# Moving the transposition of x1 out of part two: VectorE block transposes in part one, and a new order of steps in part two

## The chip, the cores and the metric

The kernel runs on one core of one Trainium2 chip. The time is device microseconds of one execution (us); the figure of a kernel is the median of its runs. Less is better.

## The reference, cut to what matters

One post-norm decoder layer on x of 4 x 2048 x 512 in full precision (fp32): causal self-attention with one head, cross-attention with 16 heads over 154 context rows, then a mixture of 8 small experts, with a layer norm behind each.

```
x = layernorm(x + self_attention(x))                  # part one: this is x1
x = layernorm(x + cross_attention(context, query=x))  # part two: q = x1 @ Wq.T, 16 heads of 32; this is x2
x = layernorm(x + mixture(x))                         # part two: gate, top 2 of 8 experts, Wv
```

## The kernel before

Two functions run one behind the other, each with its own program for every engine: TensorE (PE), VectorE (DVE), ScalarE (ACT), GpSimd (POOL) and SyncE (SP, which only issues transfers). Products are made in three passes from numbers split in two (`product`, L53 to L58): a tile t is kept as t_hi (rounded, written by ACT) and t_lo (the rest, a subtraction on DVE). An engine takes its instructions strictly in the order written, and waits on semaphores.

**Part one**, `attention_part` (L111), goes over 4 batches of 16 row tiles of 128 x 512. For tile i the steps are scores, softmax, turning the weights (pT), the product with v (pv), then `out` (L620: residual, moments) and `x1` (L633: the norm, in place in `res`). POOL computes 1/sqrt between the two, stores the tile in `x1_d` (L388) and loads the residual of a later tile (L379).

**Part two**, `post_part` (L642), goes over 16 groups of T = 4 row tiles. Four groups are in work at once: one loop body ("QAMF", run 13 times) does the queries Q of group i+3, attention A of i+2, output product, norm and gate M of i+1, mixture F of i. The order within the body is the table `SCHEDULE` (L665) of 8 lines, one for each step of heads k; every engine runs its own share of the same table in that order. Its step names:

- `x1T.t`: PE turns row tile t of x1 (4 transposes of 128 x 128 into a PSUM bank p_trp, L1052), ACT writes x1T_hi from it (L1169), DVE x1T_lo (L1260). `xq.c`: the query product; `qe.c`: ACT copies it out (L1217), and frees the scores of that chunk.
- `scores.k`: PE (L1085), then DVE adds the mask and takes maxima (L1279), and its `shift` (L1282) releases `exps.k` on ACT (L1199; halves k.0 and k.1). `norm.k`: DVE inverts the sums (L1288), POOL widens them.
- `pT.k.0`, `pT.k.1`, `pT.k.2`: PE turns the weights (L1098, L1102), ACT copies (L1185, L1188). `inv`, `pv`, `om`, `oT`: the heads' output and its scaling and split.
- `wo.t`, `wa.t`, `x2.t`: output product (PE), residual and moments (DVE, L1301 first), norm (ACT, L1207). `x2T`, `hT`: PE turns x2 and the hidden layer (L1052), split by ACT (L1169) and DVE (L1260). `gate`, `ga`, `moments`, `tanh`, `silu`, `ranks`, `weigh`: the gating. `yv`, `yw`: the mixture's products; `ye` (ACT, L1223), `ys`, `y` (DVE): its end.

PSUM sets waits of two rings: the transposes (`x1T`, `pT`, `x2T`, `hT`, `inv`) take the two banks p_trp by turns, the products (`xq`, `pv`, `wo`, `gate`, `yv`) the two banks p_mmp. A step on PE waits until whoever read the last but one step of its ring is done: for p_trp that is DVE's lo for x1T, x2T and hT, and ACT's copy for pT and inv.

SP loads the four row tiles of a group as one transfer of 1024 KB (`load_x1`, L894), once the scores of the group before are under way, besides residual tiles (L898), keys (L903, L904) and values (L909, L910).

## Time and profile before

| | us |
|---|---|
| median of 3 runs | 2782.22 (2781.67 to 2793.65) |
| the profiled execution | 2779.43 |
| its span, on which all rows below lie | 2777.9 |
| part one | 0 to about 1305 |
| part two | about 1305 to 2778 |
| one loop body of part two | 85.4 on average (10 in 854.4) |
| PE / DVE / ACT / POOL busy in those 854.4 | 797.1 / 528.9 / 568.4 / 326.0 |

Busy shares tell how much an engine has to do, not what waits for what. An idle time in brackets behind a row of the timeline is that of the engine just before the row, with what ended it. A matmul's row shows its length in the pipeline; what it costs in a stream is the distance between starts.

### The profile page before, as it was taken

The page shows a single profiled execution, that of the slowest core. Times are in us where ns is not written, and L with a number is a line of the kernel's source. Part 1 is how long each engine was busy: PE and PEld are TensorE (multiplying, and loading weights), DVE is VectorE, ACT ScalarE, POOL GpSimd, SP SyncE. Part 2 cuts the span into 40 slices and gives each one's busy share as a digit, 9 for nine tenths or more (in the row PEclk, how much of TensorE's full clock was granted, in tenths as well). Part 3 has the DMA queues.
Part 4 walks back from the last instruction along what each step waited for, and adds up shares of the span by engine and source line. Part 5 has one row for each costly group of instructions (what it writes and reads, how often), then busy time and mean ns, then how long its engine had stood idle before and what let it go on. Part 6 is the DMA issues. An engine that isn't in the chain of part 4 may idle for free.

```text
span 2777.9 us, 46482 instructions
## 1 busy us (share of the span) xinstructions
PE 2567.4 (92%) x14504; PEld 2035.0 (73%) x14504; DVE 1334.2 (48%) x4703; ACT 1232.0 (44%) x3555; POOL 664.6 (24%) x1142
## 2 busy tenths in 40 slices
PE   8999999999999999997679999999999999999986
PEld 4788878888878888885456777777777677776765
DVE  1433344333433343333346655666566665666654
ACT  1321232212322222221566666666766666766641
POOL 2110001100110011101123333334433343333432
PEclk9999999999999999998789999999999999999998
DMA  3210012000210021003011111111111111101100
GB/s 139 99 46 31 23 53 70 31 23 31 73 42 31 23 70 41 32 27 113 24 44 45 49 47 40 46 55 51 44 49 40 52 55 48 51 31 55 40 24 31
DMA packets 59861, 133.44 MB, mean 48 GB/s; under 512 B 7586, under 2 KB 10787, under 8 KB 59684
## 3 DMA queue, kind: packets, MB, share of 16 engines
q1 hardware_dynamic: 43172, 77.01, 9.0%
q0 software_dynamic: 16512, 54.38, 5.6%
q8 instruction: 73, 1.20, 0.2%
q14 instruction: 104, 0.85, 0.1%
HBM read 93.78 MB, written 37.59 MB: 47 GB/s over the span
## 4 chain that ended last, share of the span: by engine, by line
PE 29%; DVE 10%; ACT 8%; issue 5%; POOL 1%; DMA 0%; DVEq 0%; SPq 0%; ACTq 0%; POOLq 0%
PE p_mmp L56 6%; PE p_mmp L58 6%; PE p_mmp L57 6%; ACT post_probs L1199 5%; PE p_trp L1052 3%; DVE post_probs L1279 2%; PE p_trp L1098 2%; PE p_scores L1085 2%; PE p_mmp L1122 2%; PE p_mmp L1120 2%; ACT post_hT_hi L1169 1%; DVE post_x1T_lo L1260 1%; DVE post_x L1301 1%; DVE post_hT_lo L1260 1%; ACT post_pT L1185 1%
## 5 line engine op out<-in xcount | busy, mean ns | idle before, releaser
L1199 ACT ACTIVATE post_probs<-post_probs,post_shift 128x154 f32<-128x154 f32 x1024 | 418.6, 412 | 113.0 <-DVE post_shift L1282 104.9
L538 ACT ACTIVATE attn_pT_hi<-a_trp 128x512 fp32r<-128x512 f32 (+3 forms) x160 | 85.0, 532 | 549.0 <-PE a_trp L465 549.0
L1279 DVE CUSTOM_DVE_ANT_0 post_probs<-p_scores,post_mask_row 128x154 f32<-128x154 f32 x1024 | 253.6, 313 | 57.1 <-PE p_scores L1085 52.4
L56 PE MATMUL scores<-attn_xT_hi,attn_qT_lo 128*128 128x512 f32 (+3 forms) x640 | 230.2, 360 | 7.5 <-issue 5.0
L58 PE MATMUL scores<-attn_xT_hi,attn_qT_hi 128*128 128x512 f32 (+3 forms) x640 | 230.5, 360 | 0.0
L57 PE MATMUL scores<-attn_xT_lo,attn_qT_hi 128*128 128x512 f32 (+3 forms) x640 | 230.1, 360 | 0.0
L56 PE MATMUL a_mmp<-attn_v_hi,attn_pT_lo 128*128 128x512 f32 x544 | 222.6, 409 | 1.8 <-DVE attn_pT_lo L605 1.8
L58 PE MATMUL a_mmp<-attn_v_hi,attn_pT_hi 128*128 128x512 f32 x544 | 213.3, 392 | 0.0
L57 PE MATMUL a_mmp<-attn_v_lo,attn_pT_hi 128*128 128x512 f32 x544 | 212.2, 390 | 0.0
L613 DVE CUSTOM_DVE_ANT_0 attn_probs<-scores,attn_alibi 128x512 f32<-128x512 f32 (+3 forms) x160 | 97.9, 612 | 225.0 <-PE scores L58 222.1
L1199 ACT ACTIVATION_READ_ACCUMULATOR post_probs<-post_probs,post_shift 128x1 f32 x1024 | 192.5, 188 | 0.0
L1098 PEld LDWEIGHTS p_trp<-ident,post_probs 128*128 128x128 f32 x1024 | 120.4, 142 | 57.5 <-issue 28.4
L605 DVE TENSOR_TENSOR attn_pT_lo<-a_trp,attn_pT_hi 128x512 fp32r<-128x512 f32 (+3 forms) x160 | 97.0, 607 | 128.0 <-ACT attn_pT_hi L538 126.8
L1052 PE MATMUL p_trp<-ident,post_x 128*128 128x128 f32 x512 | 87.5, 297 | 69.4 <-DVE post_x1T_lo L1260 34.2
L1098 PE MATMUL p_trp<-ident,post_probs 128*128 128x128 f32 x1024 | 136.4, 274 | 15.1 <-DVE post_x1T_lo L1260 14.2
L388 POOL DMA_DIRECT2D x<-attn_res x64 | 37.5, 586 | 469.1 <-DVE attn_res L635 450.7
L56 PEld LDWEIGHTS scores<-attn_xT_hi,attn_qT_lo 128*128 128x128 f32 x640 | 121.3, 189 | 26.0 <-issue 8.6
L1185 ACT ACTIVATE post_pT<-p_trp 128x512 f32<-128x512 f32 x256 | 135.3, 578 | 2.5 <-PE p_trp L1098 2.5
L1288 DVE RECIPROCAL post_inv_sum<-post_row_sum 128x8 f32<-128x8 f32 x128 | 25.5, 199 | 226.2 <-ACT post_probs L1199 185.7
L57 PEld LDWEIGHTS scores<-attn_xT_lo,attn_qT_hi 128*128 128x128 f32 x640 | 121.3, 190 | 17.3
L58 PEld LDWEIGHTS scores<-attn_xT_hi,attn_qT_hi 128*128 128x128 f32 x640 | 121.4, 190 | 15.6
L980 POOL TENSOR_TENSOR post_inv_wide<-post_inv_sum,post_ones 128x256 f32<-128x256 f32 x128 | 77.8, 608 | 224.2 <-DVE post_inv_sum L1288 224.2
(229 smaller groups left out, 6415.8 us busy)
## 6 DMA issues: line engine op xcount, KB each, us to landing
attn_x_in<-xT_tiles_in SPq DMA_DIRECT2D x64, 256.0 KB, 2.7
attn_res<-x_rows_in POOLq DMA_DIRECT2D x64, 256.0 KB, 2.9
x<-attn_res POOLq DMA_DIRECT2D x64, 256.0 KB, 2.4
post_x<-x SPq DMA_DIRECT2D x16, 1024.0 KB, 5.2
post_x_res<-x SPq DMA_DIRECT2D x64, 256.0 KB, 2.6
result<-post_y POOLq DMA_DIRECT2D x64, 256.0 KB, 2.4
post_kT<-ctx_kT SPq DMA_DIRECT2D x16, 308.0 KB, 3.5
post_vm<-ctx_vm SPq DMA_DIRECT2D x16, 256.0 KB, 2.9
```

What stands on the lines that cost most here:

```text
L56: pe.matmul(out, ll, rh, start=start, stop=False, skip_group_check=skip)
L57: pe.matmul(out, lh, rl, start=False, stop=False, skip_group_check=skip)
L58: return pe.matmul(out, lh, rh, start=False, stop=stop, skip_group_check=skip)
L538: act.activation(pT[m % 2][0][:, 0:w], trp[bank_of("tr", kind, key)][:, 0:w], ACT.Copy) \
L605: dve.tensor_tensor(pT_lo[:, 0:w], trp[k][:, 0:w], pT_hi[:, 0:w].bitcast(F32), ALU.subtract).then_inc(tr_free[k], 1)
L613: dve.tensor_tensor_reduce(probs[i % 2][:, start:start + w], scores[k][:, 0:w], bias[:, at:at + w], 1.0, CUT, ALU.add, ALU.max, chunk_max[ ...
L980: pool.tensor_tensor(inv_wide[:, t % 4], sums.unsqueeze(3).broadcast_to(wide), ones[:].unsqueeze(2).unsqueeze(3).broadcast_to(wide), ALU.m ...
L1052: last = pe.transpose(out[:, c * P:(c + 1) * P], src[:, c * P:(c + 1) * P], ident[:])
L1098: last = pe.transpose(out[:, r * P:(r + 1) * P], probs[at % 2][:, 4 * k + r, 0:P], ident[:])
L1185: act.activation(pT[:, 0:4, t * P:(t + 1) * P], trp[k][:].rearrange("p (r n) -> p r n", r=4), ACT.Copy).then_inc(tr_free[k], 1)
L1199: act.activation(head, head, ACT.Exp, bias=shift[:, at % 2, j:j + 1], scale=float(DH) ** -0.5, accum_out=row_sum[:, at % 2, j:j + 1]).then ...
L1279: dve.tensor_tensor_reduce(probs[n % 2][:, j, :], scores[:, j % 4, at:at + CTX], mask_row[:], 1.0, CUT, ALU.add, ALU.max, row_max[:, j:j + ...
```

## The change

What it does, in five points.

1. Part one: after `x1`, a new step `xt` on DVE turns each tile by 32 x 32 blocks (one STREAM_TRANSPOSE, 128 x 512, fp32) into `x1T_out`; POOL stores it as a second copy of x1 in `x1T_d`, in runs of 128 numbers (512 B). POOL waits for `xt` before it loads over the tile.
2. Part two: the 32-row pieces are loaded from `x1T_d` to their place by four transfers of 256 KB for each group (`load_x1T`), so that x1 lies turned in SBUF. The 16 transposes of a group on PE are gone, with their use of p_trp.
3. The step `x1T.t` is now ACT from SBUF to SBUF (x1T_hi), then DVE from SBUF to SBUF (x1T_lo); PE waits once, before `xq.0`.
4. `SCHEDULE` is written in a new order, and SP follows it too, by new steps `res`, `keys`, `rows`, `values`.
5. On POOL the widening of the weights' ends in `norm` stands ahead of the wait for the inverted sums.

```diff
@@ attention_part, the order of steps, and DVE
+        def turn(i):
+            return [step("xt", i)] * (i >= 0)
-                steps += weighted(i - 1, ([step("exps", i), *splits, step("q", i + 1)], turned, [], vs[1]))
+                steps += weighted(i - 1, ([step("exps", i), *splits, step("q", i + 1), *turn(i - 2)],
+                                          turned, [], vs[1]))
...
+                    elif what == "xt":
+                        dve.wait_ge(x1_ready, b * NT + i + 1)
+                        dve.wait_ge(x1T_stored[i % 2], 16 * (b * (NT // 2) + i // 2) + 16)
+                        dve.transpose(x1T_out[i % 2][:].rearrange("p j c n -> p c j n"),
+                                      r[:].rearrange("p (c j n) -> p c j n", c=C, j=4)).then_inc(x1t_ready, 1)
@@ attention_part, POOL
+                        if i > 1:
+                            pool.wait_ge(x1t_ready, b * NT + i - 1)
...
+                    for j in [i - 2] * (i > 1) + [i - 1] * (i == NT):
+                        pool.wait_ge(x1t_ready, b * NT + j + 1)
+                        pool.sem_inc(passed, 1)
+                        group = x1T_d[bass.ds(b * (NT // 4) + j // 4, 1), :, j % 4]
+                        pool.dma_start(group.rearrange("g j p n -> p (g j) n"),
+                                       x1T_out[j % 2][:].rearrange("p j c n -> p j (c n)")).then_inc(x1T_stored[j % 2], 16)
@@ post_part, one line of SCHEDULE of eight, and the rings
-        pT.2.0 pT.2.1 yv.0 norm.3 hT.0 pT.2.2 x2.2 scores.4 x1T.3 yw.0 ye.0 xq.0 x2.3 exps.4.0 qe.0 exps.4.1 split.1
+        pT.2.0 pT.2.1 yv.0 norm.3 res.1 pT.2.2 x2.2 hT.0 scores.4 x2T.0 yw.0 ye.0 x2.3 exps.4.0 exps.4.1 x1T.0 split.1
...
-    TRANSPOSES = ("x1T", "pT", "x2T", "hT", "inv")
-    SPLIT = ("x1T", "x2T", "hT")
+    TRANSPOSES = ("pT", "x2T", "hT", "inv")
+    SPLIT = ("x2T", "hT")
@@ post_part, SP
-            def load_x1(g):
-                sp.dma_start(x1[:], x1_d[bass.ds(g * T, T)].rearrange("t p n -> p t n")).then_inc(x1_in, 16)
+            def load_x1T(g):
+                tiles = x1T_d[bass.ds(g, 1)].rearrange("g j t (a k) n -> j k (g t a) n", a=4)
+                for j in range(4):
+                    sp.dma_start(x1[Q * j:Q * j + Q].rearrange("k t a c n -> k (t a) (c n)"), tiles[j]).then_inc(x1T_in, 16)
...
+                    elif what == "keys" and q is not None:
+                        sp.wait_ge(s_out, a * NH + NH)
+                        load_keys(q)
+                    elif what == "rows" and q is not None and more:
+                        sp.wait_ge(x1T_ready, q * T + T)
+                        load_x1T(q + 1)
@@ post_part, POOL: the second instruction of norm now stands first
+                        pool.wait_ge(exp_done, g * (EXPS * NH) + EXPS * (t + 1))
+                        pool.tensor_tensor(probs_end[k][:, :, 0:CREM], probs[k][:, :, P:CTX],
...
                         pool.wait_ge(inv_ready, g * NH + t + 1)
@@ post_part, PE
-                    if what == "x1T":
-                        if at == 0:
-                            pe.wait_ge(x1_in, 16 * (q + 1))
-                        turn(x1[:, at, :], C, what, at)
-                    elif what == "xq":
-                        if at == 0:
-                            tr_out("x1T", T - 2)
-                            tr_out("x1T", T - 1)
+                    if what == "xq":
+                        if at == 0:
+                            pe.wait_ge(x1T_ready, q * T + T)
@@ post_part, ACT
-                        high(x1T[0][:, :, at * P:(at + 1) * P], C, what, at)
+                        if at == 0:
+                            act.wait_ge(x1T_in, 64 * (q + 1))
+                            if kind != "Q":
+                                act.wait_ge(q_out, q * C)
+                        act.activation(x1T[0][:, :, at * P:(at + 1) * P].rearrange("p c (a n) -> p a c n", a=4),
+                                       x1[:, at], ACT.Copy).then_inc(x1T_hi_ready, 1)
@@ post_part, DVE
-                        low(x1T[1][:, :, at * P:(at + 1) * P], x1T[0][:, :, at * P:(at + 1) * P], C, what, at)
+                        dve.wait_ge(x1T_hi_ready, q * T + at + 1)
+                        x1T_high, x1T_low = (h[:, :, at * P:(at + 1) * P].rearrange("p c (a n) -> p a c n", a=4) for h in x1T)
+                        dve.tensor_tensor(x1T_low, x1[:, at], x1T_high.bitcast(F32), ALU.subtract).then_inc(x1T_ready, 1)
```

Three places of the loop body, in the order in which the instructions stand. The first is DVE behind the masked scores 2, at the turn from the table's first line to its second. Before, `x1T.0` (x1T_lo) stands between the shift and the first addition of `wa.0`:

```order
L1282 TENSOR_SCALAR post_shift<-post_row_max 128x8
L868 ISA
L1260 TENSOR_TENSOR post_x1T_lo<-p_trp,post_x1T_hi 128x4x128
L1266 ISA
L1300 ISA
L1301 TENSOR_TENSOR post_x<-p_mmp,post_x_res 128x512
```

Now (the change numbers its lines anew: L1308 is the shift, L1327 the addition):

```order
L1307 REGISTER_ALU
L1308 TENSOR_SCALAR post_shift<-post_row_max 128x8
L1292 ISA
L1326 ISA
L1327 TENSOR_TENSOR post_x<-p_mmp,post_x_res 128x512
```

The subtraction has left this stretch; so have those of `x1T.1` and `x1T.2` in the table's second line.

The second place is ACT in the table's third line. Before, behind the two copies of `pT.2` stands `hT.0`, and `x2.2` comes later:

```order
L1185 ACTIVATE post_pT<-p_trp 128x4x128
L1168 REGISTER_ALU
L1169 ACTIVATE post_hT_hi<-p_trp 128x384
L1181 REGISTER_ALU
L1188 ACTIVATE post_pT<-p_trp 128x256
L1206 REGISTER_ALU
L1207 ACTIVATE post_x<-post_x,post_offset_a,post_rstd_a 128x512
```

Now (L1206 and L1209 are the copies of pT, L1228 is the norm of x2, L1190 the hi of hT and x2T):

```order
L1206 ACTIVATE post_pT<-p_trp 128x4x128
L1202 REGISTER_ALU
L1209 ACTIVATE post_pT<-p_trp 128x256
L1227 REGISTER_ALU
L1228 ACTIVATE post_x<-post_x,post_offset_a,post_rstd_a 128x512
L1189 REGISTER_ALU
L1190 ACTIVATE post_hT_hi<-p_trp 128x384
L1189 REGISTER_ALU
L1190 ACTIVATE post_x2T_hi<-p_trp 128x512
```

`x2.2` has moved ahead of `hT.0`, and `x2T.0` has come up from the next line.

The third is ACT at the turn from the table's fifth line to its sixth, behind `ye.2`. Before, exps 6 are followed at once by the copies of `pT.5`:

```order
L1223 ACTIVATE post_y<-p_mmp 128x512
L873 REGISTER_ALU
L1196 REGISTER_ALU
L1199 ACTIVATE post_probs,post_row_sum<-post_probs,post_shift 128x154 x8
L1181 REGISTER_ALU
L1185 ACTIVATE post_pT<-p_trp 128x4x128
```

Now (L1249 is ye, L1220 the exponentials, L1239 x1T_hi):

```order
L1249 ACTIVATE post_y<-p_mmp 128x512
L897 REGISTER_ALU
L1217 REGISTER_ALU
L1220 ACTIVATE post_probs,post_row_sum<-post_probs,post_shift 128x154 x8
L1239 ACTIVATE post_x1T_hi<-post_x 128x4x4x32 x2
L1202 REGISTER_ALU
L1206 ACTIVATE post_pT<-p_trp 128x4x128
```

Two x1T_hi stand between them now; one stands so ahead of the copies of `pT.3` and one ahead of those of `pT.4`.

## Rows read from the trace of the kernel before

**Rows 1.** The page: busy time, share and instructions of each engine.

```profile
PE 2567.4 (92%) x14504; PEld 2035.0 (73%) x14504; DVE 1334.2 (48%) x4703; ACT 1232.0 (44%) x3555; POOL 664.6 (24%) x1142
```

**Rows 2.** Stretches: length, busy of PE, PEld, DVE, ACT, POOL; clock; DMA.

```profile
1661.40:1747.70 86.30, 80.66 (x539) 61.87 (x535) 52.89 (x226) 56.77 (x187) 32.60 (x54) 0.98 0.14 48
1747.70:1832.50 84.80, 79.16 (x540) 60.70 (x536) 52.91 (x226) 56.91 (x188) 32.63 (x54) 1.00 0.15 48
...
1661.40:2515.80 854.40, 797.09 (x5292) 611.47 (x5288) 528.92 (x2251) 568.41 (x1862) 325.99 (x531) 0.99 0.15 48
```

**Rows 3.** PE's waits in ten loop bodies, 1661.4 to 2515.8: total, times, longest.

```profile
PE p_trp L1052 <- DVE post_x1T_lo L1260: 25.3, 10, 2.5
PE p_trp L1098 <- DVE post_x1T_lo L1260: 10.9, 10, 1.7
PE p_mmp L56 <- DVE post_x1T_lo L1260: 7.9, 10, 0.8
PE p_trp L1052 <- ACT post_pT L1185: 5.5, 10, 0.6
```

**Rows 4.** Timeline of PE: start, length; four transposes, then the next product.

```profile
1900.26 0.66 PE L1052 MATMUL p_trp<-ident,post_x 128*128 128x128 f32 x4
1900.67 0.48 PE L56 MATMUL p_mmp<-post_w_hi,post_hT_lo 128*128 128x512 f32 x1
```

**Rows 5.** Timeline of all engines, lines one and two of the table.

```profile
1928.41 0.20 DVE L1288 RECIPROCAL post_inv_sum<-post_row_sum 128x8 f32<-128x8 f32 x1 [3.23 <-issue]
...
1936.02 0.69 DVE L1260 TENSOR_TENSOR post_x1T_lo<-p_trp,post_x1T_hi 128x512 fp32r<-128x512 f32 x1
...
1943.59 0.68 DVE L1260 TENSOR_TENSOR post_x1T_lo<-p_trp,post_x1T_hi 128x512 fp32r<-128x512 f32 x1
...
1946.90 0.68 DVE L1301 TENSOR_TENSOR post_x<-p_mmp,post_x_res 128x512 f32<-128x512 f32 x1
...
1948.10 1.06 PE L1120 MATMUL p_mmp<-post_pT,post_vm 128*32 128x512 f32 x8
```

**Rows 6.** Timeline of all engines, lines four and five of the table.

```profile
1965.87 0.42 DVE L1260 TENSOR_TENSOR post_hT_lo<-p_trp,post_hT_hi 128x256 fp32r<-128x256 f32 x1 [0.75 <-ACT post_hT_hi L1169]
...
1966.82 0.48 PE L56 MATMUL p_mmp<-post_w_hi,post_hT_lo 128*128 128x512 f32 x1
...
1968.53 0.60 PE L1109 MATMUL p_trp<-ident,post_inv_wide 128*128 128x128 f32 x4
1968.61 0.69 DVE L1260 TENSOR_TENSOR post_x2T_lo<-p_trp,post_x2T_hi 128x512 fp32r<-128x512 f32 x1
...
1973.26 0.62 ACT L1204 ACTIVATE post_oT_hi<-post_attended 128x512 fp32r<-128x512 f32 x1
...
1973.78 1.06 ACT L1185 ACTIVATE post_pT<-p_trp 128x512 f32<-128x512 f32 x2
...
1974.66 0.49 PE L1052 MATMUL p_trp<-ident,post_hid 128*128 128x128 f32 x3
```

**Rows 7.** Timeline of ACT: the norm of x2 (`x2`), and a copy of queries (`qe`).

```profile
1954.87 0.82 ACT L1207 ACTIVATE post_x<-post_x,post_offset_a,post_rstd_a 128x512 f32<-128x512 f32 x1
...
1998.12 0.60 ACT L1217 ACTIVATE post_qT<-p_mmp 128x512 f32<-128x512 f32 x1 [3.20 <-PE p_mmp L58]
```

**Rows 8.** Lines of part one: ns shortest/median/longest, first and last start.

```profile
L515 ACT ACTIVATE attn_xT_hi<-attn_x_in x64: 613/617/633, 61.4 to 1086.9; 128x512 fp32r<-128x512 f32 x64
...
L635 DVE TENSOR_SCALAR attn_res<-attn_res,attn_moments,attn_rstd x64: 536/539/549, 108.0 to 1298.7; 128x512 f32<-128x512 f32 x64
```

**Rows 9.** PE's waits in part one, 60 to 1282: total, times, longest.

```profile
PE a_mmp L56 <- DVE attn_res L625: 11.8, 8, 1.9
```

**Rows 10.** DMA issues: KB each, median us from issue to landing.

```profile
post_x<-x SPq DMA_DIRECT2D x16, 1024.0 KB, 5.2
```

**Rows 11.** Timeline at the turn from part one to part two.

```profile
1304.88 0.37 SPq L895 DMA_DIRECT2D post_x<-x  x1
...
1317.62 0.77 PE L56 MATMUL p_mmp<-post_x1T_hi,post_wq_lo 128*128 128x512 f32 x1 [1.46 <-DVE post_x1T_lo L1260]
```

98 lines of the change are left out of this document (49 added, 49 removed), and 6 rows, old and new, of the table STAGE.

## The prediction

> **What bounds the kernel now.** I read the page's busy shares first: PE is busy for 92% of the span, no other engine for more than 48% [rows 1]. So time goes only where PE gets less to do or waits less. Then the stretches by loop body of part two, where PE's share of work is cut: ten bodies take 854.4 us, 85.4 each, and PE is idle in them for 854.4 - 797.1 = 57.3 us, 5.7 each [rows 2]. Then PE's waits in those ten bodies, the view that decides: three of them are for x1T_lo on DVE, 25.3 + 10.9 + 7.9 = 44.1 us, 4.4 in each body, and every one comes once per body [rows 3]. The reader should see there that a step which PE itself has begun (the transposition) is waited for by PE, because DVE gets to its subtraction late. ACT and DVE are busy for 57 and 53 of 85 us: neither is a bound by its share, but both work in order, so where a step stands in their order can hold PE up.
>
> **What part two loses.** The four transposes of a tile take 1900.67 - 1900.26 = 0.41 us of PE's stream [rows 4]; four tiles make 1.6 us per body. The waits for x1T_lo are 4.4 us per body [rows 3]. The clock adds something: a body at granted clock 1.00 takes 84.8 us, one at 0.98 takes 86.3, and the mean of 85.4 lies between [rows 2]; the one wait of 2.5 us is the longest that goes. If nothing else came late, a body would fall from 85.4 to 84.8 - 1.6 - 4.4 = 78.8 us. I do not believe that, because of what is late next. I walk the new order through one body with the durations of the old trace.
>
> *Lines one and two of the table.* PE comes to pv.0 earlier by three transpositions and two waits: 3 x 0.41 + 2.5 + 1.1 = 4.8 us. But pv.0 takes the bank that wo.2 filled, and so needs the first addition of wa.2 on DVE. DVE runs nearly without a gap from its first instruction of the body (1928.41, behind 3.2 us that its own loop turn costs it) to that addition at 1946.90 [rows 5]. The change takes three subtractions out of this stretch; each holds DVE for 0.6 us, from one start to the next, in all 1.8. The addition then starts at about 1945.1 and ends at 1945.8, and PE can start pv.0 at 1946.0 instead of 1948.10 [rows 5]. So these lines gain 2.1 us, not 4.8; the waits on PE change their name, from x1T_lo to wa.0 and wa.2 (L1301), and one for ACT's copy of pT.1.
>
> *Lines three to seven, where ACT is late.* The unit here is the way from yw on PE to hT of the next line: yw starts at 1966.82 and ends at 1968.53, then ACT copies y, copies inverse, does eight exponentials, splits oT (at 1973.26) and copies pT.4 from 1973.78, the two in 1.06; PE starts hT.2 at 1974.66 [rows 6]. hT.2 needs the bank of the first copy, free at 1974.31: the slack was 0.35 us. The new order puts x1T_hi on ACT ahead of these copies. From SBUF it should take what the same form takes in part one, 0.62 us [rows 8]. Hence new waits of PE:
> - line three: x2.2 (0.82 [rows 7]) now stands ahead of hT.0 on ACT; yw.0 waits 0.8 for it.
> - lines three to four: pT.3.1 takes the bank of x2T.0, and x2T_lo ends 3.0 us after hT_lo (1966.29 to 1969.30 [rows 6]), since the masked scores stand between. PE covers 1.7 (yw) and 0.4 (half of pT.3): a wait of 0.9.
> - line four: x1T_hi.0, then x1T_lo.0 ahead of ga.0 and hT_lo.1 on DVE: 0.25 and 0.7.
> - line five: one x1T_hi, 0.6 against a slack of 0.35 at the first copy and less at the second: 0.65, and 0.15 for hT_lo.
> - line six: two x1T_hi, 1.2 us: 0.75 + 0.15 + 0.15.
> - line seven: scores.0 now follows xq.0 directly and needs qe.0, 0.60 on ACT [rows 7] with 0.5 of hand-overs; pT.6.2 covers 0.3: 0.8.
>
> Together 5.3 us. What goes in the same lines: one transposition (0.4), the wait of xq.0 for x1T_lo (0.8 [rows 3]), one of 0.55 for ACT's copy of pT [rows 3] and two small ones (0.35 together): 2.1. These lines lose 3.2 us. The last line stands as before.
>
> One body: 84.8 - 2.1 + 3.2 = 85.9, and 0.2 for what is left of slow clock: 86.0 against 85.4. Thirteen bodies: **+7 us**, with an uncertainty of 1.5 us each, since the walk adds six waits each smaller than 1 us. The short bodies ahead and behind I put at nothing, within 3 us: there PE has idle time anyway.
>
> **What part one pays.** 64 block transposes on DVE. No row shows one. The nearest is a one-input pass over the same 128 x 512 in SBUF, 0.54 us [rows 8]; the other end is twice that, if the form ran at half its rate. I take 0.6, because it too is one pass. They lie beside PE's work: DVE is idle for most of part one. PE waits there for DVE's `out` eight times, 11.8 us in all [rows 9], at the short tiles that begin a batch; xt stands ahead of such an `out` where it can add its own length. Eight times 0.3 is **+2.5 us**, between 0 and 8 x 1.1 = 9; a gain is excluded, since nothing is taken from part one. POOL's extra transfers and its wait for xt come one tile later than the store of the same tile, and are covered by a tile's products.
>
> The Trainium skill bears on this price: the page "VectorE: DVE Perf Modes", section on the three transpose paths, states 311 ns for a 128 x 128 bf16 tile on VectorE. By that page four of them would be 1.24 us, an estimate, and part one would pay some 8 x 1.0 = 8 us; the row above gives half of that, and no run here shows the form in fp32.
>
> **The turn between the parts.** Part two's first transfer is issued at 1304.88 and its first query product starts at 1317.62 [rows 11]. Now the last xt and two more stores come ahead of the turn: +3 us. Then the group's 1 MB comes in four times as many pieces; it took 5.2 us in one transfer [rows 10], it is at least that now, and four times that, 21, is the other end. I take 8. Behind it ACT and DVE need four times 0.62 and one 0.69, 3.2 us, where 7.5 lay between the landing (1304.88 + 5.2) and that product before. That is +3 + 3 - 4, and the small tables that ACT waits for first are queued behind three more issues, +1: **+3 us**, from 0 to +14.
>
> In the loop the same transfer has time: it starts when x1T_lo.3 is done, some 10 us before scores.0, for a group that is used a body later. But the keys of the next group stand behind it on SP's queue, and scores.0 needs them. With 8 us they are in time, just.
>
> The Trainium skill, "DMA: Bandwidth & Descriptors", specifications, names 512 B as the least size at which a transfer runs at line rate, and these runs are exactly 512 B. By that rule the load stays near its 5.2 us and the keys are never late; no row here shows a 512 B run.
>
> **Sum.** On the profiled execution, 2779.4: +7 + 2.5 + 3 = 2792. The median of the runs shown is 2782.2, 2.8 above it. I forecast **2794 us**, 0.4% above the median.
>
> **Rivals.**
> A. *The waits stay gone.* ACT and DVE have idle time of about 28 and 32 us per body; if their new steps fall into it, the 5.3 us of new waits in lines three to seven are half or less. Each us per body is 13 us. With half of them, a body takes 86.0 - 2.7 = 83.3 and the kernel 2794 - 35 = 2759; with none, 80.7 and 2725. For it: every wait of my list is small, and one hand-over estimated 0.2 us too long, six times over, makes 1.2 us per body. Against it: the slack of 0.35 us at hT.2 is read, not guessed. Chance 0.30.
> B. *The load is late, the slower side.* Mechanism: four transfers of 512 B runs ahead of the keys on one queue. It decides from 10 us of load on: every us more delays scores.0 by one us, 13 in all. With 13 us, 2794 + 39 = 2833; at 21 us it would be 2794 + 143. For it: the count of pieces is four times that of before. Against: the DMA share is 0.14 [rows 2]. Chance 0.10.
> C. *Part one is not idle enough.* If a transpose takes 1.1 us or more and stands on the way of `out` in the first quarter of each batch, 16 tiles x 1.1 = 18 us instead of 2.5: 2810. Chance 0.12.
> The walk as written: 0.48.
>
> **How the numbers follow.** The walk's own range is 2794 +/- 20 (1.5 us x 13). The range of 8 in 10 reaches into A down to 2730 and into B up to 2830. About 0.5% (14 us) is what a measurement of this kernel tells from no change. Faster by more than that (below 2768): most of A and a tenth of the walk, 0.30. Slower (above 2796): a third of the walk, B and C nearly whole, 0.35. Within: the rest, 0.35.
>
> **What would show it.** In the profile of the changed kernel: waits of PE p_mmp for DVE L1327 (the addition) in lines one and two, of PE p_trp for ACT's copies (L1206) and for x2T_lo, each once per body, and none for x1T_lo; a body of 85 to 87 us at a clock of 0.99 to 1.00; x1T_hi at 0.62 us; STREAM_TRANSPOSE near 0.6; the load's landing under 10 us. A body below 83 us means that the walk's waits are not there, and A holds. Waits of scores for the keys' transfer mean B; waits of a_mmp for `out` of more than 20 us in part one mean C.

## The result, and the profile after

The changed kernel takes 2767.04 us, the median of 5 runs (2761.23 to 2769.32), against 2785.25 for the kernel before in 5 runs (2781.67 to 2793.65): a ratio of 0.9929, with a 95% interval of 0.9908 to 0.9950. It is 0.7% faster. The prediction was 2794 with the sign of a slight loss; the range of 2730 to 2830 holds the time.

The profiled execution took 2768.37 us, with a span of 2766.5, against a span of 2777.9 before. The page's line of engines after, to be read against [rows 1]:

```profile
PE 2542.2 (92%) x14248; PEld 1994.0 (72%) x14248; DVE 1380.5 (50%) x4767; ACT 1230.6 (44%) x3555; POOL 726.0 (26%) x1208
```

PE has 256 matmuls fewer, DVE 64 instructions more, POOL 66 more. Ten loop bodies, 1660.14 to 2503.00, and two single ones, in the columns of [rows 2]:

```profile
1660.14:2503.00 842.86, 787.65 (x5132) 588.34 (x5127) 532.36 (x2251) 567.73 (x1861) 333.24 (x531) 1.00 0.19 49
1660.14:1744.42 84.28, 78.77 (x523) 58.82 (x519) 53.25 (x226) 56.77 (x187) 33.32 (x54) 1.00 0.19 49
1829.00:1913.04 84.04, 78.77 (x524) 58.85 (x520) 53.26 (x226) 56.78 (x188) 33.34 (x54) 1.00 0.19 49
```

A body takes 84.3 us instead of 85.4, and the granted clock is 1.00 in all of them, where 5 of the 13 bodies before stood at 0.98. PE's waits in these ten bodies (total, times, longest), against [rows 3]:

```profile
PE p_mmp L1141 <- DVE post_x L1327: 14.2, 10, 1.4
PE p_trp L1078 <- DVE post_hT_lo L1286: 8.2, 20, 0.6
PE p_mmp L56 <- DVE post_hT_lo L1286: 7.0, 20, 0.4
PE p_scores L1106 <- ACTq L1245: 5.9, 10, 0.6
PE p_trp L1078 <- ACT post_pT L1206: 5.0, 10, 0.5
PE p_trp L1119 <- DVE post_x2T_lo L1286: 4.8, 10, 0.5
PE p_trp L1123 <- ACT post_pT L1206: 4.4, 20, 0.2
PE p_mmp L56 <- DVE post_x L1327: 3.0, 7, 0.7
```

The sum is 52.5 us in ten bodies, hardly less than the 55.5 of before, which are the four rows of [rows 3] and these two:

```profile
PE p_trp L1052 <- DVE post_hT_lo L1260: 3.5, 20, 0.2
PE p_trp L1102 <- ACT post_pT L1185: 2.4, 10, 0.3
```

What changed is the names and the sizes: the waits for x1T_lo (44.1 us) are gone, and in their place stand eight kinds of wait, none longer than 1.4 us.

Where the 11.4 us of the span lie. The columns are cut at the same events in both traces: first and last store of x1, first query product, first and fourteenth tanh.

| stretch | before | after | difference | predicted |
|---|---|---|---|---|
| to the first store of x1 | 109.29 | 111.43 | +2.1 | 0 |
| first to last store of x1 | 1190.68 | 1191.11 | +0.4 | +2.5 |
| turn: last store to first query product | 17.65 | 23.48 | +5.8 | +3 |
| short bodies, to the first tanh | 174.87 | 166.83 | -8.0 | 0 |
| 13 bodies | 1108.17 | 1094.78 | -13.4 | +7 |
| the rest | 177.24 | 178.87 | +1.6 | 0 |

The first row is not the change's doing: a kernel whose part one was that of before had its first store at 112.1 (k2_table_after below). The second cannot be read to a microsecond: of the eleven kernels with the changed part one five take 1187 to 1188 us from the first to the last store and six 1191 to 1193, and the five lack a fall of the clock early in part one that the others have (here at 392 us). The rows "turn" and "short bodies" must be taken together, as is shown under k7_tables_first.

### The profile page after: what moved, and what is told of

Its sections match the earlier page's. It is cut to its first block, busy times and chain, and to the rows that moved or that the text cites. A ratio compares the mean times of both kernels' runs of the same rounds, so it can differ in the third digit from the quotient of the medians.

```text
span 2766.5 us, 46504 instructions
## 1 busy us (share of the span) xinstructions
PE 2542.2 (92%) x14248; PEld 1994.0 (72%) x14248; DVE 1380.5 (50%) x4767; ACT 1230.6 (44%) x3555; POOL 726.0 (26%) x1208
## 4 chain that ended last, share of the span: by engine, by line
PE 19%; ACT 13%; DVE 12%; issue 7%; POOL 1%; DMA 1%; DVEq 0%; ACTq 0%; SPq 0%; POOLq 0%
ACT post_probs L1220 8%; PE p_mmp L56 4%; PE p_mmp L58 4%; PE p_mmp L57 4%; DVE post_probs L1305 3%; PE p_scores L1106 1%; PE p_mmp L1143 1%; PE p_mmp L1141 1%; PE p_trp L1119 1%; DVE post_x L1327 1%; ACT post_y L1249 1%; DVE post_hT_lo L1286 1%; ACT post_x1T_hi L1239 1%; PE p_trp L1078 1%; DVE post_stats L1412 1%
## 5 line engine op out<-in xcount | busy, mean ns | idle before, releaser
L1220 ACT ACTIVATE post_probs<-post_probs,post_shift 128x154 f32<-128x154 f32 x1024 | 418.6, 412 | 157.6 <-DVE post_shift L1308 152.3
L1220 ACT ACTIVATION_READ_ACCUMULATOR post_probs<-post_probs,post_shift 128x1 f32 x1024 | 192.7, 188 | 0.0
L1206 ACT ACTIVATE post_pT<-p_trp 128x512 f32<-128x512 f32 x256 | 135.6, 580 | 2.3 <-PE p_trp L1119 2.3
L56 PE MATMUL p_mmp<-post_x1T_hi,post_wq_lo 128*128 128x512 f32 x256 | 108.7, 425 | 27.6 <-DVE post_x1T_lo L1456 27.6
L393 POOL TENSOR_TENSOR attn_spread<-attn_moments,attn_eps 128x1 f32<-128x1 f32 x64 | 12.0, 187 | 459.5 <-DVE attn_moments L647 459.5
L538 ACT ACTIVATE attn_v_hi<-a_mmp 128x512 fp32r<-128x512 f32 x64 | 38.3, 599 | 207.9 <-PE a_mmp L58 203.8
```

What stands on the lines that cost most here:

```text
L56: pe.matmul(out, ll, rh, start=start, stop=False, skip_group_check=skip)
L538: act.activation(v[0][:, i, :], mmp[bank_of("mm", kind, key)][:], ACT.Copy).then_inc(v_hi, 1)
L1206: act.activation(pT[:, 0:4, t * P:(t + 1) * P], trp[k][:].rearrange("p (r n) -> p r n", r=4), ACT.Copy).then_inc(tr_free[k], 1)
L1220: act.activation(head, head, ACT.Exp, bias=shift[:, at % 2, j:j + 1], scale=float(DH) ** -0.5, accum_out=row_sum[:, at % 2, j:j + 1]).then ...
```

## The experiments

Theory 1 at the start: the way of transposing gains (no step of PE that DVE must finish), and the new places of the steps cost. Its rival: the new places are what gains. Twelve kernels were run; for each the ratio to the kernel before, run beside it, is given with its 95% interval.

### The way without the places, and the places without the way

**k1_table_before**: the changed kernel with the old table (SP's new steps added to it). Its edit, one line of eight:

```diff
-        pT.1.0 pT.1.1 wo.2 norm.2 res.0 weigh pT.1.2 x2.0 scores.3 wa.2 wo.3 ...
+        pT.1.0 pT.1.1 wo.2 norm.2 res.0 weigh x1T.1 pT.1.2 x2.0 scores.3 x1T.2 wa.2 wo.3 ...
```

> The changed kernel with the table of the kernel before: x1T.0 to x1T.3, xq.0, hT.0, the gate and x2T steps stand where they stood, but x1T is still a copy on ACT and a subtraction on DVE from the loaded blocks. Theory 1 (the way of transposing is what helps: PE no longer has a step that DVE must finish): DVE still has three subtractions in lines one and two, but nothing of them waits for PE, so pv.0 starts some 0.8 us earlier than before; the wait of xq.0 (0.8) and four transposes (1.6, of which 0.4 behind pv.0) go, and ACT's later lines are as light as before. That is a body of 82.5 to 83.5 us and a kernel of about 2750. Rival (the places are what helps: x1T out of the lines where DVE is full): the body stays at 84.5 to 85.4 and the kernel at 2775 to 2785, slower than the changed kernel.

Measured: 2789.28 us, ratio 1.0012 (1.0004 to 1.0021). The whole gain is gone. PE's three largest waits in ten bodies, and the line of those bodies:

```profile
PE p_mmp L1141 <- DVE post_x L1327: 31.1, 10, 3.1
PE p_mmp L56 <- DVE post_x1T_lo L1456: 11.8, 10, 1.2
PE p_mmp L56 <- DVE post_x L1327: 9.0, 10, 1.4
...
1667.57:2525.17 857.60, 792.42 (x5132) 598.78 (x5128) 531.36 (x2251) 564.91 (x1862) 327.19 (x531) 0.98 0.19 48
```

pv.0 starts 28.42 us into a body, 0.87 earlier than before (29.29). The number is the expected one, but by luck, since the reason is another. DVE's steps at the start of line one, from the inverse of the sums to the end of `ranks`, take 5.0 us in the kernel before (4.8 to 5.7 in the bodies from the second on) and 4.1 in this one and in the changed kernel. From there to pv.0 it is 14.49 us before and 14.28 here, only 0.2 less. In the kernel before DVE stands still in `ranks` between two operations that follow each other, here 0.70 us (the numbers in brackets); the same two operations in k1_table_before have 0.03 between them:

```profile
1759.03 0.19 DVE L1344 TENSOR_TENSOR post_s<-post_both 128x32 f32<-128x32 f32 x1
1759.92 0.19 DVE L1345 TENSOR_REDUCE post_s_max<-post_s 128x4 f32<-128x32 f32 x1 [0.70 <-DVE post_s L1344]
...
1764.21 0.19 DVE L1370 TENSOR_TENSOR post_s<-post_both 128x32 f32<-128x32 f32 x1
1764.44 0.19 DVE L1371 TENSOR_REDUCE post_s_max<-post_s 128x4 f32<-128x32 f32 x1
```

The gap is there in every body from the second on (0.54 to 1.46 us) in the three kernels with the old part one (before, k2, k11), and in none of the eleven with the new one, k3_part_one with its old part two among them. So it goes with part one's program, and not with how x1 is turned in part two; why, no run shows. The other 0.23 us of the 0.93 go with POOL's new order: `ranks` without the gap takes 4.31 in k3_part_one and k4_pool_before, which have the old one.

In this kernel xq.0 still waits for x1T_lo.3 (1.2), since that subtraction stands behind the masked scores on DVE in that place, however x1 was turned; and the waits of line two are now one of 3.1 us, behind which the clock falls in every body (0.96 in 2, 0.98 in 11 of 13). The part of theory 1 that said the places cost is wrong. So is its claim that a gain comes as soon as none of the subtractions waits for PE and ACT.

**k2_table_after**: the kernel before with the new table, PE transposing at the new places.

```diff
-        pT.3.0 pT.3.1 yv.1 norm.4 ys.0 hT.1 pT.3.2 scores.5 x2T.0 ... om.1 oT.1
+        pT.3.0 pT.3.1 gate.0 norm.4 ga.0 ys.0 yv.1 pT.3.2 hT.1 scores.5 x2T.1 ... om.1 oT.1 x1T.1
```

> The kernel before with the table of the changed kernel: PE transposes x1 as before, but at the new places (x1T.0 to x1T.3 at the ends of lines three to five, xq.0 in line seven, hT.0 behind x2.2, gate.0 early). Theory 1 (the way helps, the places cost): lines one and two gain as in the changed kernel (pv.0 near 26.4 us into the body instead of 29.3), but four transposes of 0.41 us and their handing over from ACT to DVE stand in lines where ACT is late: a body of 85.5 to 87.5 us, kernel 2785 to 2810. Rival (the places help): a body of 84.3 to 85, kernel 2768 to 2780.

Measured: 2981.82 us, ratio 1.0710 (1.0695 to 1.0725), far outside both. PE's largest wait in ten bodies, and their line:

```profile
PE p_trp L1098 <- DVE post_x1T_lo L1260: 108.0, 30, 4.7
...
1698.16:2699.17 1001.01, 846.85 (x5291) 650.28 (x5287) 526.48 (x2251) 569.05 (x1861) 326.71 (x531) 0.94 0.13 41
```

Three times in a body the transposition at a line's end fills a bank that the next line's pT needs, and x1T_hi on ACT stands behind eight exponentials: 3.6 us each time on average. Lines one and two gain as expected: from the end of `ranks` to pv.0 it is 12.46 us here and in the changed kernel, against 14.49 before, which is what three subtractions of 0.68 take. So neither half of the change gains anything alone. The new places are only to be had because PE and its two banks no longer take part; and taking part no longer is worth nothing in the old places. The two have no separate shares of the 18 us.

### Part one and POOL

**k3_part_one**: part one as changed, part two as before.

```diff
-        attention_part(nc, xT, rest, ..., a["slope"], x1)
+        attention_part(nc, xT, rest, ..., a["slope"], x1, x1T)   # the changed function; x1T is stored, not read
```

> Part one of the changed kernel (64 block transposes on DVE, 64 more stores, POOL's extra waits) with part two of the kernel before, which does not read what they store: this is what part one pays by itself. The trace of the changed kernel shows the last store of x1 2.57 us later than before, 2.1 of it ahead of the first store at 109 us and 0.06 per batch behind that. Theory 1: the transposes cost 0.4 to 0.6 us in all, the 2.1 belong to how the first loads land and come and go, and the turn adds 3 (last transpose and two stores), so 2786 to 2791. Rival C (part one has no room): more than 10 us, 2795 or more.

Measured: 2794.13 us, ratio 1.0034 (1.0022 to 1.0045): 8 us more than before, not 10 and not 2. First to last store take 1192.2 us, against 1192.1 in k2_table_after with the old part one: the transposes cost nothing that can be seen beside the spread of some 4 us, and rival C falls (PE's waits for `out` are 11.7 us). The turn takes 20.55 us instead of 17.65: +2.9, for the last transpose and two stores. The profiled execution was one of the two slowest of nine (2800.82). Some 10 us of it stand in the thirteen bodies, 86.0 each instead of 85.2, though their code is that of before. What differs is PE's waits: 0.3 to 0.6 us at pT.1.1 and 2.75 at x1T.2, where before has 0.8 to 1.75 and 2.52; and the clock is at 0.98 or below in 12 of 13 bodies. The wait at pT.1.1 is shorter since the gap in DVE's `ranks` is not there. PE then waits the longer at x1T.2, and the dips of the clock behind that wait (below) cost more than the gap did: the bodies at 0.98 take 86.0 here and 86.2 before, but there are more of them.

**k4_pool_before**: the changed kernel with POOL's `norm` in its old order.

```diff
-  wait exp_done; probs_end (probs_ready); wait inv_ready; inv_wide (inv_spread)
+  wait inv_ready; inv_wide (inv_spread); probs_end (probs_ready)
```

> The changed kernel with POOL's two operations of a norm step in the order of the kernel before (the spread of the inverse sums ahead of the copy of the last 26 columns). Theory 1: in the loop PE does not wait for either (the trace shows no wait on them in the ten bodies), so the time is that of the changed kernel within 3 us, 2764 to 2770; in the short bodies the copy comes 0.6 us later, and PE's waits there grow by some 0.5 us each time it stands behind it. Rival: the copy of the last columns is what released pT.k.2 early, and eight steps of 0.6 us per body come back in part, 1 us or more per body, 2780 or more.

Measured: 2767.80 us, ratio 0.9935 (0.9922 to 0.9948), as the changed kernel. The short bodies take 1.7 us more (168.52 against 166.83), but that is not POOL's order: k7_tables_first and k5_weigh_later, which have the new one, take 168.85 and 168.82. In the loop DVE's `ranks` take 4.31 us instead of 4.08, and bodies 84.28 instead of 84.21. Point five of the change is worth nothing that these runs show in the time.

### What still holds PE up in the changed kernel

**k6_copies_early**: the four copies x1T_hi on ACT get a step of their own, `x1H`, in line one; DVE's subtractions stay.

```diff
-  ... scores.2 values wo.0 gate_exp exps.2.0 wa.0 ...
+  ... scores.2 values wo.0 gate_exp x1H.0 x1H.1 x1H.2 x1H.3 exps.2.0 wa.0 ...
-                    elif what == "x1T":      # on ACT
+                    elif what == "x1H":
```

> The changed kernel with the four ACT copies of x1T_hi moved: all four behind gate_exp in line one, where ACT waits 4.4 us for the shift of the masked scores; the subtractions on DVE stay where they are. Theory 3 (the copies in lines four to six made the new waits there): hT.1, hT.2 and hT.3 are no longer held up by them; that gives back 0.4 us in line four, 0.5 in line five and 0.7 in line six, some 1.3 to 1.6 us per body, for nothing in line one: body 82.7 to 83, kernel 2747 to 2750. Rival (the waits there are DVE's: the subtractions stand ahead of hT_lo): less than 0.5 us per body, 2761 or more.

Measured: 2721.09 us, ratio 0.9776 (0.9762 to 0.9789): 46 us faster than the changed kernel (43 by the two ratios), where 18 were expected. One body and the waits that are left in ten:

```profile
1887.78:1969.05 81.27, 77.77 (x524) 59.11 (x520) 53.28 (x226) 56.68 (x188) 33.02 (x54) 1.00 0.20 51
...
PE p_mmp L1141 <- DVE post_x L1327: 14.2, 10, 1.4
PE p_scores L1106 <- ACTq L1245: 5.9, 10, 0.6
PE p_trp L1119 <- DVE post_x2T_lo L1286: 4.8, 10, 0.5
```

By PE's starts against the same body of the changed kernel nothing moves up to yv.1 in line four; then PE is 0.87 us earlier at the end of line four, 1.88 at that of line five, 2.74 at that of line six, and 2.8 from there on. The expectation had added up only the waits that the list shows, 1.3 to 1.6 us. The rest was in the gaps of 0.1 to 0.3 us ahead of rows such as these, of line five and the start of line six of the changed kernel (before, the first starts 0.68 us behind the start of the last chunk of yv, and the second 0.33 behind the first; here 0.96 and 0.58):

```profile
2050.89 0.55 PE L1078 MATMUL p_trp<-ident,post_hid 128*128 128x128 f32 x3
2051.47 0.41 PE L1123 MATMUL p_trp<-ident,post_probs_end 128*128 128x128 f32 x2
2053.15 0.66 PE L1078 MATMUL p_trp<-ident,post_x 128*128 128x128 f32 x4 [0.54 <-DVE post_hT_lo L1286]
2061.39 0.52 PE L1078 MATMUL p_trp<-ident,post_hid 128*128 128x128 f32 x3 [0.50 <-ACT post_pT L1206]
```

Only two of these four rows show a wait, but all four are late.

The edit moved more than ACT's copies, though, and the run does not say which part is worth what. In the changed kernel x1T_lo.1 on DVE starts as its copy ends, beside a subtraction of POOL, and takes 1.36 us; DVE gets to hT_lo 0.7 us after its copy on ACT is done, and that is the wait of 0.54 above. With the copies early DVE subtracts 1.8 us ahead of that subtraction of POOL (which starts at 2020.37), in 0.69 us, and hT_lo follows its copy at once (first three rows the changed kernel, the others k6_copies_early):

```profile
2049.93 1.27 POOL L1014 TENSOR_TENSOR post_oT_lo<-post_attended,post_oT_hi 128x512 fp32r<-128x512 f32 x1 [2.67 <-ACT post_oT_hi L1225]
2050.39 1.36 DVE L1456 TENSOR_TENSOR post_x1T_lo<-post_x,post_x1T_hi 128x512 fp32r<-128x512 f32 x1 [2.52 <-ACT post_x1T_hi L1239]
2052.67 0.42 DVE L1286 TENSOR_TENSOR post_hT_lo<-p_trp,post_hT_hi 128x256 fp32r<-128x256 f32 x1
...
2018.54 0.69 DVE L1456 TENSOR_TENSOR post_x1T_lo<-post_x,post_x1T_hi 128x512 fp32r<-128x512 f32 x1 [0.22 <-DVE post_attended L1320]
2022.11 0.43 DVE L1286 TENSOR_TENSOR post_hT_lo<-p_trp,post_hT_hi 128x256 fp32r<-128x256 f32 x1 [1.09 <-ACT post_hT_hi L1190]
```

x1T_lo.1 takes 1.36 us in every body of the changed kernel and 0.69 in every one of this; x1T_lo.2 takes 0.85 and 0.68. So the rival, that DVE's subtractions make part of the waits, is not excluded: their places in the table stayed, but not their times and lengths.

13 bodies at 2.76 make 36 us. The short bodies are 5.7 us shorter (161.16 against 166.83). The rest is the start, without the early fall of the clock, and the turn.

**k5_weigh_later**: the changed kernel, one step moved.

```diff
-        ... norm.2 res.0 weigh pT.1.2 x2.0 scores.3 wa.2 wo.3 ...
+        ... norm.2 res.0 pT.1.2 x2.0 scores.3 wa.2 weigh wo.3 ...
```

> The changed kernel with one step moved: weigh (nine operations of DVE, some 3.5 us from the first to the last) stands behind wa.2 in line two instead of ahead of the masked scores. Theory 2 (in lines one and two DVE's order sets PE's time, by what stands ahead of the addition of wa.2): the addition comes over 1.4 us earlier, pv.0 waits no more (1.42 us in each body now), and nothing else is late, since hT.0 needs weigh only 5 us later: body 84.3 to 82.9, kernel 2767 - 13 x 1.4 = 2749. Rival (another chain is as late, ACT's inverse or the probabilities): the wait moves to it and the body stays above 84, kernel 2762 to 2767.

Measured: 2772.59 us, ratio 0.9964 (0.9950 to 0.9978), 5.5 us slower than the changed kernel. The wait of pv.0 is gone, and the one behind it is as long, in nine bodies:

```profile
PE p_mmp L56 <- DVE post_x L1327: 15.3, 15, 1.5
```

weigh now stands ahead of wa.3, whose bank yv.0 takes.

**k9_weigh_in_gap**: k6_copies_early, with weigh behind om.0.

```diff
-        ... res.0 weigh pT.1.2 ... wa.3 exps.3.1 om.0 oT.0
+        ... res.0 pT.1.2 ... wa.3 exps.3.1 om.0 weigh oT.0
```

> The changed kernel with the copies of x1T_hi early (as in k6_copies_early) and weigh behind om.0, where DVE has idled for 3.7 us in every body; ahead of wa.3, where k5_weigh_later put it, it only held up the next addition. Theory 2, as mended (lines one and two are DVE's, and a step moved out of them must go where DVE is idle): the wait of pv.0 (1.43) goes and nothing takes its place but at most 0.4 us at hT.0, which needs weigh: body 80.1 to 80.5, 12 to 17 us off the 2721 of k6_copies_early, 2704 to 2709. Rival (hT.0 or the next stage waits for all of it): 2718 or more.

Measured: 2730.30 us, ratio 0.9804 (0.9790 to 0.9818), 9 us slower than k6_copies_early (8 by the ratios). The rival: hT.0 waits for all of it.

```profile
PE p_trp L1078 <- DVE post_hid L1405: 20.4, 10, 2.1
```

And weigh itself has become longer, by an operation of POOL beside it (timeline; a row of POOL, then one of DVE):

```profile
1920.84 1.29 POOL L1014 TENSOR_TENSOR post_oT_lo<-post_attended,post_oT_hi 128x512 fp32r<-128x512 f32 x1
1920.93 1.25 DVE L1398 TENSOR_TENSOR post_weight<-post_rank,post_den 128x32 f32<-128x32 f32 x1
```

L1398 takes 0.19 us in its old place.

**k12_addition_first**: k6_copies_early, with the addition of wa.2 ahead of the masked scores and its statistics (`ws.2`) behind them.

```diff
-        ... x2.0 scores.3 wa.2 wo.3 ...
+        ... x2.0 wa.2 scores.3 ws.2 wo.3 ...
```

> As k6_copies_early, with one addition of DVE moved: that of wa.2 (0.69 us), which frees the bank that pv.0 takes, stands ahead of the masked scores of line two; its statistics stay behind them. Theory 2: the bank is free some 2 us earlier and the wait of pv.0 (1.43 us) goes; the masked scores, and with them the exponentials, come 0.7 us later, which pT.2.1 may show again with up to 0.6 us: body 80.0 to 80.7 instead of 81.45, kernel 2701 to 2712. Rival (the masked scores are on the same path, and what PE does not wait at pv.0 it waits at pT.2): body 81.2 or more, 2717 or more.

Measured: 2725.34 us, ratio 0.9785 (0.9771 to 0.9798), no gain over the 0.9776 of k6_copies_early. pv.0 waits no more, and pT.2.1 waits 1.43 us instead:

```profile
PE p_trp L1119 <- ACT post_inverse L1214: 14.3, 10, 1.4
```

Three times (k5, k9, k12) the wait of pv.0 was taken away, and three times it came back under another name. Theory 2 in its first form, that one addition holds line two up, is wrong. The masked scores, the addition, weigh and the next addition together fill DVE from PE's scores.3 to om.0, and each of them has someone waiting.

**k7_tables_first**: the changed kernel, the small tables loaded first at the turn.

```diff
-            load_x1T(0)
-            load_keys(0)
             load_small()
+            load_x1T(0)
+            load_keys(0)
```

> The changed kernel with the four small tables of part two loaded ahead of x1T and of the keys instead of behind them. Theory: at the turn ACT's first instruction waits for the last small table, which lands 8.5 us behind its issue, queued behind 1 MB of x1T; with the tables first, ACT starts on x1T when that has landed, some 4 us earlier (the first query product 19 instead of 23 us behind the last store of x1): kernel 2763. Rival (x1T itself lands as late): within 1 us.

Measured: 2766.18 us, ratio 0.9935 (0.9921 to 0.9948): the rival. The tables' first reader starts 5.0 us behind their first issue (1310.77 to 1315.75) instead of 9.9 (1312.38 to 1322.32), and ACT then waits for x1T until 1321.31, 8.7 us behind that load's first issue at 1312.58. The turn takes 20.52 us, as in all the others that load x1T (20.5 to 21.1 in nine kernels); the 23.48 of the changed kernel's profiled execution is 2.4 to 3.0 above them. What it lost at the turn it got back behind it. Turn and short bodies together take 190.3 us there and 189.4 to 189.6 in k4, k5 and k7, where the short bodies alone take 168.5 to 168.9. The kernel before has 192.5 for the two.

**k8_all_three**: weigh behind wa.2, the copies early, the tables first.

```diff
-  (the changed kernel)
+  (the edits of k5_weigh_later, k6_copies_early and k7_tables_first)
```

> The changed kernel with all three: weigh behind wa.2, the copies of x1T_hi early, the small tables first. If the three are independent the gains add: 18 + 18 + 4 us, kernel 2727; if they share a wait, the sum is less, down to 2745. A body of 81.5 to 82 us, at a clock of 1.00 throughout.

Measured: 2730.19 us, ratio 0.9813 (0.9800 to 0.9827). The time lies in the expected range, 2727 to 2745, but by luck: 18, 18 and 4 us were to be added, and taken singly the three edits had given -5.5, +46 and +1. Against k6_copies_early it is 9 us slower.

### The clock

The dips lie close behind PE's longest wait. Stretches of 3 us round it, in a body of the kernel before (the wait of 2.53 ends at 1686.95), then in one of k1_table_before (3.10, ends at 1695.72):

```profile
1682.40:1685.40 3.00, 2.02 (x25) 1.48 (x23) 2.57 (x12) 2.25 (x5) 2.16 (x6) 1.00 0.54 163
1685.40:1688.40 3.00, 1.45 (x6) 1.35 (x7) 3.00 (x15) 0.29 (x1) 0.00 (x0) 0.72 0.00 0
1688.40:1691.40 3.00, 3.00 (x11) 2.40 (x10) 2.66 (x9) 2.63 (x10) 0.04 (x1) 0.71 0.00 0
1691.40:1694.40 3.00, 3.00 (x19) 1.34 (x18) 1.62 (x4) 2.10 (x9) 1.67 (x6) 1.00 0.34 87
```

```profile
1694.57:1697.57 3.00, 1.85 (x10) 0.68 (x11) 2.77 (x6) 3.00 (x14) 0.69 (x2) 0.94 0.00 0
1697.57:1700.57 3.00, 3.00 (x11) 2.33 (x10) 1.66 (x4) 2.04 (x7) 2.07 (x8) 0.50 0.65 152
```

At 0.50 PE runs at the lower of its levels, 1.2 GHz. A body with one such dip takes 1.5 us longer than one without [rows 2]. Every dip in the thirteen bodies of any of these kernels lies at such a wait.

**k11_before_weigh**: the kernel before, weigh behind om.0.

```diff
-        ... wo.2 norm.2 weigh x1T.1 ... om.0 oT.0
+        ... wo.2 norm.2 x1T.1 ... om.0 weigh oT.0
```

> The kernel before, with weigh behind om.0 and nothing else. This shows what PE's longest wait (2.52 us, at x1T.2 in each body) is worth with the old way of transposing, and whether the clock follows it. Theory 4 (the dips of the granted clock are behind that wait: none in 13 bodies of the changed kernel at 1.42, 6 of 13 at 2.52, all at 2.75 and at 3.12): the wait falls below 1.5 us, all bodies are at 1.00 and take 83 to 83.8 us instead of 85.2, kernel 2757 to 2768. Rival (the dips come from something else in the body): dips remain with the wait gone, body 84 to 84.5. Or hT.0, which stood a line earlier here, waits for weigh in its place: body 84.8 or more.

(The 6 of 13 in it should read 5.) Measured: 2780.29 us, ratio 0.9979 (0.9968 to 0.9990). x1T.2 waits 0.46 us instead of 2.52, and none of the 13 bodies has a dip there; but hT.0 now waits 1.7 for weigh (the third branch of the expectation), and 4 of the 13 have a dip behind that. So the dip moves with the wait, and the bound of 1.5 to 2.5 us that the expectation drew is too high.

**k10_gate_ahead**: k9_weigh_in_gap, gate.2 ahead of scores.0.

```diff
-        ... pT.6.2 scores.0 xq.1 qe.1 y.3 gate.2 exps.0.0 ...
+        ... pT.6.2 gate.2 scores.0 xq.1 qe.1 y.3 exps.0.0 ...
```

> As k9_weigh_in_gap, and gate.2 on PE stands ahead of scores.0 instead of behind xq.1, to cover the wait of scores.0 for ACT's copy of the first query product (0.59 us in each body of the changed kernel, and 0.63 by the starts). Theory: that wait goes, body 0.6 us shorter than in k9_weigh_in_gap, 2697 to 2701. Rival (the masked scores, 1.8 us later, hold up the exponentials of line seven): as slow as k9_weigh_in_gap or slower.

Measured: 2771.72 us, ratio 0.9940 (0.9918 to 0.9961): 41 us slower than k9_weigh_in_gap. The wait of scores.0 (0.59) is gone; the exponentials that stand behind it are late, and pT.7.2 waits 2.05 us. A body with a dip behind each of two waits, and one with none:

```profile
1655.74:1741.82 86.08, 80.82 (x523) 61.25 (x519) 54.09 (x225) 57.08 (x187) 33.07 (x53) 0.96 0.19 48
...
1911.51:1994.07 82.56, 77.45 (x524) 58.97 (x520) 54.09 (x225) 56.79 (x188) 33.09 (x53) 1.00 0.19 50
```

Of the 41 us some 12 are the wait itself (13 x 0.9, a body with no dip against the 81.65 of k9_weigh_in_gap) and the most of the rest the clock: here 12 of 13 bodies have a dip, in k9_weigh_in_gap 2, with the same wait of 2.0 at hT.0.

Bodies below 1.00, by the longest wait of PE in a body: 1.4 to 1.5 us, none (the changed kernel, k4 to k8, k12); 1.7, 4 of 13 (k11); 2.0 once, 2 of 13 (k9); 2.52, 5 of the 12 that have it (before); 2.0 twice, 12 of 13 (k10); 2.75, all 12 that have it (k3); 3.1, all 12 (k1, and its other body at 2.69); 4.7, all 13 (k2). The length does not decide alone: 1.7 brought more dips than 2.0, and with the same wait some bodies have one and others not. What else decides, these runs do not show.

## Why the prediction was wrong

**What bounds the kernel, and which waits go**: right. PE's waits decide, the 4.4 us for x1T_lo went, and almost as much came in their place. That the waits on PE would be for the addition (L1327), for ACT's copies (L1206) and for x2T_lo came so, with more of the kind beside them.

**The step that failed is the sum for one body**, "86.0 against 85.4": at a clock of 1.00 the walk gave 85.9, and a body took 84.2 on average and 84.04 at best; the forecast of +7 us for thirteen bodies (13 x 0.6 would have been 7.8) came as -13.4. Two terms were mis-sized (the new waits of lines three to seven and what goes in them), and in lines one and two a stretch of DVE that the walk took as unchanged became shorter. Term by term, from PE's starts in a body at 1.00 of each kernel:

| term | predicted | measured |
|---|---|---|
| lines one and two, to pv.0 | -2.1 | -2.9 (29.29 to 26.38) |
| line three: yw.0, pT.3.1 | +0.8, +0.9 | +0.6, +0.7 |
| line four | +0.95 | +1.1 |
| line five | +0.8 | +0.9 |
| line six | +1.05 | +0.9 |
| scores.0 on qe.0 | +0.8 | +0.6 |
| what goes in lines three to seven | -2.1 | -2.6 |

- *Lines one and two.* The part that the walk priced was right: from the end of `ranks` to pv.0 a body takes 14.49 us before (at 1.00) and 12.46 after, 2.03 less, where 1.8 for the subtractions and 0.3 for the hand-overs had been taken. The other 0.9 are `ranks` itself, 5.0 us before and 4.08 after: 0.7 for the gap that went with part one's program and 0.23 for POOL's order. The walk let DVE start as before and had no term for either. pv.0 follows that stretch directly (12.46 us behind it in every body of the changed kernel, of k2 with the gap, and of k4 with POOL's old order), and the end of the body follows pv.0 (57.67 us in every body). Against it, DVE's first instruction comes 0.26 us later on average.
- *New waits.* Each is in the line where it was foreseen, and the six sum to 4.8 instead of 5.3. k6_copies_early shows the three of lines four to six apart: 2.76, predicted as 2.8. That is in part luck: in line five 0.65 was to come from ACT's copies and 0.15 from hT_lo, and hT_lo's share is 0.54, since x1T_lo there takes 1.36 us and not the 0.69 that the walk took. Still the prediction was nearer than the later expectation for that kernel, because it walked the hand-overs and did not add up a list of waits.
- *What goes.* It was read from the idle times in brackets, [rows 3]: 0.8 for xq.0 and 0.55 for the copy of pT. By the starts these cost 0.96 and 0.87: the row behind a wait, and the one after it, start late by more than the bracket shows.

Three errors, all to the same side (0.8, 0.5 and 0.5), make 1.6 to 1.9 us per body, 13 times: 20 of the 24 us between 2792 and the profiled 2768. The first is nearly half of it, and it is luck of the change: `ranks` being 0.93 us shorter in 12 bodies makes 11 us, more than the 5.8 that the loop gained at equal clock. Without it the bodies would be slightly longer than before at equal clock, an estimate from these distances (2.18 us more behind pv.0, 2.03 less ahead of it, 0.26 more at DVE's start). That is the forecast's sign, with a smaller size.

Rival A did not happen: nine tenths of the new waits are there, and a body below 83 was not reached. Only its remark that hand-overs could be estimated too long fits the 0.5 us of the new waits.

**The short bodies, put at nothing**: they gained 8.0 us, the second wrong step; 2 of the 8 only make up for the late turn of that execution, and 6.0 to 6.4 is what k4, k5 and k7 gain. "There PE has idle time anyway" was true (PE waits up to 5.4 us at a time there for copies of pT), but the idle time hangs on ACT's and DVE's chain, which the change made shorter. The old table with the new way gains 3.0 of it (171.83 in k1_table_before, POOL's order with it); the new table brings the other 3.

**Part one, +2.5**: +0.4 in the profile and nothing in k3_part_one, both within the spread of part one. The transpose takes 704 ns, not 600, but no `out` was held up by it: PE's waits for `out` are 11.7 us, against 11.8 [rows 9].

```profile
L657 DVE STREAM_TRANSPOSE attn_x1T<-attn_res 128x512 f32<-128x512 f32 x64 | 45.1, 704 | 0.5
```

By the Trainium skill, "VectorE: DVE Perf Modes", the three transpose paths, the estimate was 1.24 us; the trace gives little more than half, in fp32 and as one instruction over 128 x 512.

**The turn, +3**: +5.8 in the profiled execution and 2.9 to 3.4 in the nine other kernels that load x1T, so the term was right, but for the wrong reasons: k3_part_one has +2.9 by the last transpose and its stores alone, and the dearer load is made up for by what no longer stands behind it. The load, taken at 8 us, took 8.7 (k7_tables_first). The first rows of the turn after:

```profile
1302.54 0.58 POOL L398 DMA_DIRECT2D x<-attn_res  x1 [1.25 <-DVE attn_res L652]
...
1309.10 1.93 SPq L921 DMA_DIRECT2D post_x<-x1T  x4
...
1313.80 0.67 SPq L916 DMA_DIRECT2D post_shifts<-shifts_in  x1
...
1322.32 0.20 ACT L1184 ACTIVATE post_alpha<-post_alpha 128x1 f32<-128x1 f32 x1 [27.14 <-DMA post_shifts<-shifts_in]
```

**The clock**: named, but taken as a number for the mean (0.2) and not as a rival. The number is nearly right: the walk let 0.4 of the 0.6 us of slow clock go, and all of it went. It is the larger half of the gain in the loop: the eight bodies of before at 1.00 take 84.66 on average, the five at 0.98 take 86.18, and the thirteen of after 84.21. So 13 x 0.45 = 5.8 us of the 13.4 come at equal clock, and 5 x 1.52 = 7.6 are the dips that are gone. The change took PE's longest wait from 2.52 to 1.42 us, which by the counts above is why the dips are gone; the sum of the waits fell by 0.3 us per body alone.

**Rival B** did not happen: scores.0 waits for qe.0, never for the keys, in any of the kernels.

## What to carry to other kernels

Moving a step off the busiest engine is worth what its new places allow: neither half of this change gained alone, and the best version (2721 us, 2.2% faster than before) came from splitting the step once more, so that ACT does its half where it idles and DVE's half no longer runs into POOL's subtraction. Cost a hand-over by the distance between starts on the waiting engine, with and without it, and not by the idle time that a list of waits shows; here the list held half of it. Compare the durations of the stretches that the change does not touch, too: here 0.9 us per body, twice the net gain at equal clock, came from a stretch of DVE whose code had stayed the same. Where one engine is full over a stretch and every step of it has a waiter, reordering inside that stretch only renames the wait.
